# Two half-array matmuls in place of two full ones in the gate and up products of an expert layer

**Trace summary.** One profiled execution on the slowest core, in us unless ns is written; L12 is line 12 of the kernel. 1 busy time (PEld: TensorE's weight loads), 2 busy tenths in 40 slices (PEclk: granted clock), 3 DMA queues, 4 the chain that ended last, 5 costly groups with the idle time before them and its releaser, 6 DMA issues.

```text
span 653.4 us, 10176 instructions
## 1 busy us (share of the span) xinstructions
PE 551.1 (84%) x3648; PEld 530.5 (81%) x3648; DVE 368.5 (56%) x882; ACT 248.5 (38%) x509; POOL 241.3 (37%) x182
## 2 busy tenths in 40 slices
PE   5787678998999999999993277298889778999997
PEld 5676568898899999999993277297879678999997
DVE  0736574864655455455551676975875653445553
ACT  0323434133445355364431043454544323343431
POOL 1400400176447656567443642744753300011300
PEclk9978766999999999999997599695878667999999
DMA  9900000086267576575621230000010100000001
GB/s 347 363 1 1 1 1 1 7 308 203 101 214 255 178 259 222 181 266 195 212 61 56 79 132 1 1 1 2 0 68 2 66 1 1 1 2 1 1 1 56
DMA packets 23623, 62.79 MB, mean 96 GB/s; under 512 B 6336, under 2 KB 16480, under 8 KB 20896
## 3 DMA queue, kind: packets, MB, share of 16 engines
q1 hardware_dynamic: 17504, 55.59, 23.7%
q0 software_dynamic: 1728, 3.54, 1.7%
q10 hardware_dynamic: 4352, 3.15, 1.5%
HBM read 53.32 MB, written 8.95 MB: 95 GB/s over the span
## 4 chain that ended last, share of the span: by engine, by line
PE 72%; DVE 17%; ACT 4%; issue 3%; POOL 2%; DMA 2%; SPq 0%; DVEq 0%; ACTq 0%
PE bank L594 21%; PE bank L611 12%; PE bank L402 10%; PE bank L418 6%; PE bank L941 4%; PE bank L955 3%; PE bank L746 2%; DVE Y L1391 2%; PE bank L815 2%; PE bank L767 2%; PE bank L913 2%; POOL G L1287 2%; PE bank L929 1%; DVE qkw L1747 1%; PE bank L978 1%
## 5 line engine op out<-in xcount | busy, mean ns | idle before, releaser
L653 POOL TENSOR_TENSOR w0l<-stage,w0h 128x768 fp32r<-128x768 f32 x32 | 58.5, 1829 | 119.3 <-ACT w0h L637 113.2
L611 PE MATMUL bank<-w0d,a0h 128*128 128x192 f32 x492 | 83.0, 327 | 1.0 <-DVE H L713 1.0
L611 PEld LDWEIGHTS bank<-w0d,a0h 128*128 128x128 f32 x492 | 79.7, 190 | 1.3 <-DVE H L713 1.3
L692 DVE TENSOR_SCALAR a0t<-bank 128x256 f32<-128x256 f32 (+1 forms) x114 | 50.8, 446 | 44.3 <-PE bank L594 44.2
L664 ACT ACTIVATE bank<-bank 128x256 f32<-128x256 f32 x96 | 35.3, 368 | 92.6 <-PE bank L594 88.0
L651 POOL TENSOR_TENSOR w0t<-stage,w0t 64x768 fp32r<-64x768 f32 x32 | 58.3, 1822 | 4.6
L594 PE MATMUL bank<-XWh,w0h 128*128 128x256 f32 x192 | 55.9, 291 | 3.6 <-DVE XWl L1622 1.4
L594 PE MATMUL bank<-XWh,w0t 128*128 128x256 f32 x192 | 54.4, 283 | 0.0
L594 PE MATMUL bank<-XWl,w0t 128*128 128x256 f32 x192 | 54.4, 283 | 0.0
L594 PE MATMUL bank<-XWl,w0h 128*128 128x256 f32 x192 | 54.4, 283 | 0.0
L594 PE MATMUL bank<-XWh,w0l 128*128 128x256 f32 x192 | 54.4, 283 | 0.0
(11 more groups left out here) (257 smaller groups left out, 1449.9 us busy)
## 6 DMA issues: line engine op xcount, KB each, us to landing
stage<-moe0w SPq DMA_DIRECT2D x17, 1536.0 KB, 7.4
w0d<-moe0d SPq DMA_DIRECT2D x17, 576.0 KB, 3.9
stage<-moe1w SPq DMA_DIRECT2D x4, 1056.0 KB, 5.0
patch<-patches SPq DMA_DIRECT2D x4, 768.0 KB, 7.9
slots_in<-zero SPq DMA_DIRECT2D x4, 768.0 KB, 17.8
XR<-slots_in SPq DMA_DIRECT2D x16, 192.0 KB, 3.7
slots_out<-YO ACTq DMA_DIRECT2D x16, 192.0 KB, 2.2
XR<-slots_in SPq DMA_DIRECT2D x16, 64.0 KB, 3.7
```

The costliest lines, as they stand in the source:

```text
L611: last = nc.tensor.matmul(bank[e_bank(qpar, t, shared)][:, 0:D], A0["h"][qpar][:, fc, t * P:(t + 1) * P], W0[par]["down"][:, fc, :], start ...
L653: ins = engine.tensor_tensor(W0[par]["l"][:, mat, :], src, W0[par]["h"][:, mat, :].bitcast(F32), ALU.subtract)
L692: nc.vector.tensor_scalar(A0["t"][fc % 2][:, 0:width], bank[2 + fc % 2][:, 0:width], LIMIT, -LIMIT, ALU.min, ALU.max).then_inc(S0["clip_re ...
```

**Old kernel.**

| | kernel before |
|---|---|
| Time, median of three | 656.84 us |
| The profiled execution's own time / its span | 655.05 us / 653.4 us |
| TensorE matmul busy (PE) | 551.1 us, 84%, x3648 |
| TensorE weight load busy (PEld) | 530.5 us, 81%, x3648 |
| VectorE busy (DVE) | 368.5 us, 56% |
| ScalarE busy (ACT) | 248.5 us, 38% |
| GpSimd busy (POOL) | 241.3 us, 37% |
| Share of the ending chain on line 594 / line 611 | 21% / 12% |
| Fifth matmul, routed (XWl by w0t), x192 | 54.4 us busy, 283 ns each |

**Computes.**

```python
def _expert(xf, W1, W2, W3):
    gate = jnp.minimum(xf @ W1, LIMIT)             # D = 192 -> I = 768
    up = jnp.clip(xf @ W3, -LIMIT, LIMIT)          # D = 192 -> I = 768
    return jax.nn.silu(gate) * up @ W2             # 768 -> 192
...
y = _expert(flat, w1s, w2s, w3s)                   # shared: all tokens
gate_h = jnp.minimum(jnp.einsum('td,edi->eti', flat, w1), LIMIT)
up_h = jnp.clip(jnp.einsum('td,edi->eti', flat, w3), -LIMIT, LIMIT)
h = jax.nn.silu(gate_h) * up_h
out_e = jnp.einsum('eti,eid->etd', h, w2)
routed = jnp.einsum('etd,te->td', out_e, combine)  # two experts for each token
```

**Change tried.** The first four matmuls of gate and then the first four of up are issued; the two fifth ones follow next to each other. Each uses 64 rows: gate's partitions 0 to 63 and up's partitions 64 to 127. The up tile therefore keeps its high parts in partitions 64 to 127 and its low parts in 0 to 63. The products of a weight's low part with a token's low part, which the fifth matmul used to add, are no longer computed.

```diff
-                for mat in range(2):
+                banks = (gate_bank(fc, c is None), 2 + fc % 2)
+                for mat, b in enumerate(banks):
                     for i, (x, w) in enumerate(e_operands(par, c, W0[par], (slice(0, P), mat,
-                                                                            slice(fc * P, fc * P + P)))):
-                        b = 2 + fc % 2 if mat else gate_bank(fc, c is None)
-                        last = nc.tensor.matmul(bank[b][:, 0:width], w, x, start=(i == 0), stop=(i == 4))
+                                                                            slice(fc * P, fc * P + P)))[0:4]):
+                        nc.tensor.matmul(bank[b][:, 0:width], w, x, start=(i == 0), stop=False)
+                for mat, b in enumerate(banks):
+                    rows = slice(64 * mat, 64 * mat + 64)
+                    last = nc.tensor.matmul(bank[b][:, 0:width], W0[par]["t"][rows, mat, fc * P:fc * P + P],
+                                            e_operands(par, c, W0[par], (slice(0, P), mat,
+                                                                         slice(fc * P, fc * P + P)))[4][0][rows],
+                                            start=False, stop=True)
                 last.then_inc(S0["gu_ready"], 1)
...
                 if two:
-                    dst = W0[par]["t"][64:P, mat, :]
-                    ins = engine.tensor_tensor(dst, src[64:P], dst.bitcast(F32), ALU.subtract)
+                    low = slice(64, P) if mat == 0 else slice(0, 64)
+                    dst = W0[par]["t"][low, mat, :]
+                    ins = engine.tensor_tensor(dst, src[low], dst.bitcast(F32), ALU.subtract)
```

**After the run.** New time over old: 1.037, so slower.

The change made the kernel slower: 679.75 us (median of nine runs) against 656.5 us for the kernel before (median of ten), a recorded ratio of 1.037 with a 95% interval of 1.034 to 1.040 (the two medians alone give 1.035). The profiled execution took 679.2 us, its span is 677.6 us, 24.2 us more than before.

The account below looks back on a forecast made before the run. The prediction took TensorE to bound the kernel where the change acts. Of a ceiling near 14.6 us (11.5 routed, 3.1 shared) it expected half, about 7 us, and predicted 650.0 us, range 641.0 to 664.0.

Parts of the forecast that it names:

- TensorE bounds the routed experts: Middle of the routed expert works: TensorE busy 67.72 of 68.00 us, so a shorter or longer step there moves the end.
- The ceiling: Fifth matmuls of gate and up: complete overlap saves 11.5 us on 96 routed pairs, 3.1 on 18 shared, near 14.6 us.
- its halving: Half-array pairs: the two 128-column weight loads overlap only in part, so half of the ceiling is gained, about 7 us.
- the sum behind 650.0 us: Routed and shared expert tiles: about 7 us gained on the pairs, giving 650.0 us.
- its strongest rival: Full/half-array changes drain the array: 0.12 us extra per entry and exit, 114 pairs, about 669.6 us; slower by over 0.2%: 0.26.
- nothing in the trace before puts 64-row matmuls between full ones: Trace of the kernel before: no such case, so an extra cost at entry and exit can't be excluded; no size given.

**Why the prediction was wrong.**

**The main cause: entering and leaving the half-array mode.** The change put two matmuls of 64 rows next to each other between matmuls of 128, and each crossing between the two kinds costs TensorE time (a change of mode, as it is called here). At a change the next weights aren't loaded ahead: between full matmuls a weight load starts 0.11 to 0.12 us ahead of its matmul, across a change both start together. The half pair starts 0.21 us after the last full matmul, the next full one 0.31 us after the pair, and the one behind that after 0.22, where full matmuls follow each other every 0.12 us. A routed tile of gate and up grew from 1.20 to 1.46 us, and a shared one from 1.76 to 1.98. With the two half matmuls separated, so that a tile changes mode four times and not two, the kernel took 737.01 us; with the same matmuls arranged so that two tiles share their changes it took 660.65; with 96 rows in place of 64, in the new order, it took 655.18, as before. A routed tile took 1.97 us with four changes, 1.46 with two and 1.265 with one on average. Over the 1.20 us of before, and counting the 0.12 us that a pair side by side saves, that is 0.77, 0.38 and 0.19 us, or 0.19 us a change each time. The time follows the number of changes, and neither the order nor a smaller row count as such.

The Trainium skill, "TensorEngine Tiling (Array Packing)", section Tiling Modes, says that changing the tiling mode, as against changing only the tile, drains TensorE. The trace agrees that only the change costs more: within half mode a further step costs 0.12 us (four half matmuls take 0.43 us to the next start, two take 0.31). How far the array empties isn't shown, as the ends of matmuls are modelled in the profile.

**Right: TensorE bounds the routed experts, so a longer step on it moves the end.** After the change it is busy in all 68.00 us of a 68 us window, and 96 routed tiles, each 0.26 us longer, 25.0 us in all, show as 20.0 us of a longer routed stretch.

**The ceiling right, its halving wrong: what the pair can save.** The ceiling of one step for each pair, 14.6 us in all, was real: with both half matmuls on the same half, so that they can't overlap, the kernel took 694.48 us, 14.7 us more than the change (a single run). The prediction halved this gain to about 7 us: matmuls with 8 columns start 0.11 us apart, and it took the two weight loads of a pair to follow each other in part at that pace. That failed: both matmuls and both loads of a pair start together, and the overlap is complete. The Trainium skill, "TensorE: Matmul & The Clock Gate", Part 3, tells of matmuls on different row groups that start some 4 ns apart; the trace agrees: 96 routed pairs are busy for 36.7 us, 382 ns a pair, where each matmul lasts 379 ns.

**The step that failed: the sum behind 650.0 us had the eight full matmuls of a tile keep their steps.** It counted a gain of about 7 us on the pairs and put the entries and exits around them at nothing; a slower kernel got a chance of 0.26. Where the prediction did price them, as its strongest rival, it took 0.12 us for an entry and 0.12 for an exit, a guess, and came to 669.6 us, a time outside its own range of 641.0 to 664.0. Measured, a pair's entry and exit cost 1.46 - 1.20 + 0.12 = 0.38 us: 0.09 over the usual step going in, 0.19 coming out and 0.10 on the step behind. With that price the sum comes to 96 x (0.38 - 0.12) = 25.0 us more for the routed tiles and 18 x 0.22 = 4.0 us more for the shared ones. The mechanism of the rival was right, and its price too low.

**Where the rest of that sum went.** Of 29.0 us the traces show 22.5: the routed stretch is 20.0 us longer, the shared one 2.5. In most routed works 0.37 us comes back at the start: the first gate matmul starts 3.77 us after the first down matmul, before it was 4.13 to 4.19 in ten of 14 works and 4.00 in the other four. With 96 rows, that is with no changes of mode, the times are those of before (4.13 to 4.15, four times 4.00), and with half as many changes 3.77 to 3.87. So the gap shrinks when changes of mode slow the matmuls. Over the 14 starts that is 4.6 us. In the shared stretch part of the loss falls where TensorE waits for VectorE anyway: its waits for VectorE's clipped up product are 2.9 us after the change and were 4.4 before.

**A hint that was there.** The prediction said that nothing in the trace before puts 64-row matmuls between full ones. That is so, but smaller ones do stand there. In layer 1's attention, matmuls of 12 rows stand ahead of full ones. These are TensorE's weight loads and matmuls of the kernel before at that place:

```profile
400.25 0.28 PEld L893 LDWEIGHTS bank<-const,sT 12*108 12x108 f32 x4 [0.97 <-issue]
400.56 1.16 PEld L913 LDWEIGHTS bank<-L1w,X 128*108 128x108 f32 x7
```
```profile
400.29 0.35 PE L893 MATMUL bank<-const,sT 12*108 12x12 f32 x4 [0.65 <-ACT sT L1128]
400.56 1.33 PE L913 MATMUL bank<-L1w,X 128*108 128x396 f32 x6
```

The full load starts at 400.56 us together with its own matmul, where in the experts a full load is ahead by 0.11 to 0.12 us. That is the picture of leaving the half mode after the change. It isn't proof: nothing there shows what the load would have done without the 12-row matmuls, and the same picture stands in the kernel before at the start of a routed work, where the matmuls on both sides have 128 rows (load at 286.95 us, matmul at 286.96). At both places the operands also change from plain fp32 to fp32r. So it was a hint at most.

**What stays open.** The profiled execution after the change is another 1.7 us longer outside the expert stretches: 0.9 us shorter ahead of them and 2.6 us longer behind them. Times of the kernel before differ by as much from run to run (655.08 to 658.08 us), so this may be no effect of the change. One difference seen there is the first projection of layer 1's attention. It takes 8.8 us (395.2 to 404 us) in place of 7.9 (373.1 to 381 us before), at a mean granted clock of 0.67 in place of 0.82, and the 110 matmuls of its line have a mean of 393 ns in place of 364. Why the clock is lower wasn't tried. What the gap at the start of a work is made of wasn't tried either.

**What to carry to other kernels.**

Halving a matmul's rows is no local edit: count the changes of mode first. Here an entry and an exit cost 0.38 us and a pair side by side saves one step of 0.12 us, so by these steps it takes more than three pairs (0.38 / 0.12 = 3.2, an estimate) in a row between entry and exit to gain anything. With one pair the kernel lost 3.5% by the medians, with two 0.7%; longer rows of pairs weren't tried. In a trace, look for weight loads that start together with their matmul where their neighbours' start a step ahead: something there keeps TensorE from preparing the next weights. It need not be a change of row count, as the starts of the works in the kernel before show. And if you can price a rival, let your range reach its time.

**What the runs showed of the hardware.**

- A matmul of 96 rows between matmuls of 128 costs what a full one costs (steps of 0.12 us, 655.18 us in all), while one of 64 rows brings the change of mode (0.21 us in, 0.31 us out, 0.22 us for the step behind).
- Two 64-row matmuls on different halves of the array, each with weights of its own and writing a bank of its own, overlap completely: 0.31 us to the next start, as for a single one, and 0.43 us if they are on the same half.
- Four 64-row matmuls on alternating halves take 0.43 us to the next full one, so in half mode the next pair follows after 0.12 us.
- The price of a change hardly depends on the columns. With 384 columns in the shared expert the steps are 0.27 us in and 0.37 us out, each 0.06 us longer than with 256, but the step between full matmuls is longer too, 0.17 us in place of 0.12. A tile takes 124.36 - 122.38 = 1.98 us where it took 1.76, so entry and exit cost 0.22 + 0.17 = 0.39 us, against 0.38 with 256 columns. TensorE's timeline of the kernel after:

```profile
122.38 0.44 PE L594 MATMUL bank<-X,w0h 128*128 128x384 f32 x1
...
123.72 0.34 PE L594 MATMUL bank<-X,w0t 128*128 128x384 f32 x1
123.99 0.44 PE L597 MATMUL bank<-X,w0t 64*128 64x384 f32 x2
124.36 0.44 PE L594 MATMUL bank<-X,w0h 128*128 128x384 f32 x1
```
